# Batched cross-attention on one core: each score matmul of 128 weight columns becomes two of 64 that write partitions 0 to 63 and 64 to 127

## The chip, the cores and the metric

The kernel runs on one core of one Trainium2 chip. The metric is the device time of one execution in microseconds (us). Instructions run on TensorE (PE; its weight loads are listed as PEld), VectorE (DVE), ScalarE (ACT), GpSimd (POOL) and SyncE (SP, which here only issues DMAs).

## The reference

```python
# x: (64, 512, 512) float32, ctx_1024: (64, 77, 512) float32
scores = jnp.einsum('brd,bfd->brf', H_real, H_fake)
weights = jax.nn.softmax(scores, axis=-1)
context = jnp.einsum('brf,bfd->brd', weights, H_fake)
return H_real + context
```

H_real is x and H_fake is ctx_1024. There are 64 batches; in each, 512 rows attend to 77 keys of width 512, and the result is added to x.

## The kernel before

A batch is the unit of work. Its 512 rows are T = 4 tiles of P = 128, the width is C = 4 chunks of 128. x arrives transposed (width on the partitions) in `x_sb`, the keys in `ctxT_sb`; both have ten slots, and SP loads seven batches ahead, each time behind the store of the batch that used the slot (`step` of `block.sync`, L166 to L178).

On TensorE one step (`step`, L296) does four things in this order, each for its own batch:

- `turn_ctx(t - 1)`, L269: four transposes of 128 by 128 of the key columns into `ctx_ps`.
- `score(t)`, L249 to L261: for each of the four row tiles t and four chunks c, one float32 matmul with 128 weight columns (rows of x) and 77 moving columns (keys) into `scores`. The 16 matmuls accumulate in groups of four over c. The trace records each as two weight loads and two matmuls, so 32 pairs for a batch.
- `turn_probs(t - 1)`, L279: four transposes of the probabilities into `pT_ps`.
- `attend(t - 2)`, L292: eight matmuls of 128 weight columns and 512 moving columns, in float32r (the values are split by hand into a high and a low part), into four `context` banks.

The softmax around it: DVE takes the row maxima from `scores` (`find_max`, L403), ACT the exponentials and their sums (L343), DVE the reciprocals (L411), POOL the products (`normalise`, L218), and TensorE turns them. ACT copies the turned tiles out as high parts (L315), DVE subtracts for the low parts (`low_ctx`, `low_probs0`, `low_probs1`, all recorded at L377) and adds the context to x (`add`, L372), and SP stores.

The order on every engine is written out by hand; engines meet only through counting semaphores. The score matmuls need the batch loaded and, from the third batch on, the exponentials of two batches before (L254). The last of them raises `scores_ready`, for which `find_max` waits. The lines that set the order on TensorE are these:

```python
turn_ctx(Batch(i, t - 1))
score(Batch(i, t))
turn_probs(Batch(i, t - 1))
attend(Batch(i, t - 2))
```

Of the kernel before, what the change touches and what calls it, by code (L numbers as in the profile page):

```python
# [41 lines left out]
P = 128  # L42
UNROLL = 10
Q = 32
AHEAD = UNROLL - 3
DMA = 16
WARM = 12
# [14 lines left out]
def cross_attention(nc, xT, ctxT, outT):  # L62
    B, _, T, C, _ = xT.shape
    K = ctxT.shape[3]
    R = T * P
    Z = K - 2 * Q
    assert 0 < Z and 2 * Z <= Q and R == C * P
    assert UNROLL % 2 == 0 and 2 < AHEAD and C * R * 4 <= 4 * 2048

# [5 lines left out]
    with ExitStack() as stack:  # L75
        def sbuf(name, shape, dtype=F32):
            return stack.enter_context(nc.sbuf_tensor(name, shape, dtype))

        def psum(name, shape):
            return stack.enter_context(nc.psum_tensor(name, shape, F32))  # L80
# [4 lines left out]
        x_sb = [sbuf(f"x_sb{s}", [P, T, C, P]) for s in range(UNROLL)]  # L85
        ctxT_sb = [sbuf(f"ctxT_sb{s}", [P, C, K]) for s in range(UNROLL)]
# [13 lines left out]
        scores = [psum(f"scores{s}", [P, 512]) for s in range(2)]  # L100
# [33 lines left out]
        def tiles(bank):  # L134
            return bank[:, 0:T * K].rearrange("p (t k) -> p t k", t=T)

        def steps(engine, step, end, rounds=ROUNDS):

            for t in range(PEEL):
                step(0, t)  # L140
            with engine.Fori(0, rounds) as i:
                for u in range(UNROLL):
                    step(i, PEEL + u)
            for t in range(PEEL + rounds * UNROLL, end):
                step(0, t)
# [3 lines left out]
        @block.sync  # L149
        def _(sp):  # L150
            def load(b):
                sp.dma_start(ctxT_sb[b.slot][:], ctxT[b.index]).then_inc(ctx_loaded[b.slot], DMA)  # L152
                if b.offset > 0:
                    sp.dma_start(x_sb[b.slot][:], xT[b.index]).then_inc(x_loaded[b.slot], DMA)
                    return

                for t in range(T):
                    sp.dma_start(x_sb[0][:, t], xT[0, :, t]).then_inc(first_loaded[t] if t else x_loaded[0], DMA)  # L158

            def store_by_chunk(b):  # L160

                for c in range(C):
                    sp.wait_ge(chunk_added, b.index * C + c + 1)
                    sp.dma_start(outT[b.index, :, :, c], x_sb[b.slot][:, :, c]).then_inc(stored[b.slot], DMA)

            def step(i, t):  # L166
                if t >= B:
                    store_by_chunk(Batch(i, t - 2))
                elif t >= 2:
                    b = Batch(i, t - 2)  # L170

                    sp.wait_ge(chunk_added, b.index * C + C)
                    sp.dma_start(outT[b.index], x_sb[b.slot][:]).then_inc(stored[b.slot], DMA)
                if UNROLL <= t + AHEAD < B:
                    b = Batch(i, t + AHEAD)

                    sp.wait_ge(stored[b.slot], b.round * DMA)
                    load(b)  # L178

            for t in range(UNROLL):  # L180
                load(Batch(0, t))

            steps(sp, step, rounds=ROUNDS - 1, end=B + 2)

            for s in range(UNROLL):
                by_chunk = s in ((B - 2) % UNROLL, (B - 1) % UNROLL)
                stores = len(range(s, B, UNROLL)) + (C - 1 if by_chunk else 0)
                sp.wait_ge(stored[s], stores * DMA)

        @block.gpsimd  # L190
        def _(pool):
# [6 lines left out]
            def arrange_ctx(b):  # L198

                cols, source = ctx_cols[b.parity], ctxT_sb[b.slot]  # L200
                nc.gpsimd.tensor_copy(cols[:, :, 0:K], source[:])  # L201
                nc.gpsimd.tensor_copy(cols[:, :, K:K + Z], source[:, :, 2 * Q:K])  # L202
                nc.gpsimd.tensor_copy(cols[:, :, 3 * Q:P], source[:, :, 0:Q]).then_inc(ctx_cols_ready, 1)  # L203

# [7 lines left out]
            def normalise(b):  # L212

                scale = inv_sum[b.parity][:].unsqueeze(2)
                for cols, keys in ((slice(0, K), slice(0, K)), (slice(K, K + Z), slice(2 * Q, K)),
                                   (slice(3 * Q, P), slice(0, Q))):
                    source = exps[b.parity][:, :, keys]
# [20 lines left out]
        @block.tensor  # L238
        def _(pe):

            pe.wait_ge(ones_ready, 1)
            for n in range(WARM):
                nc.tensor.matmul(context[n % C][:], ones[:, 0:P], ones[:], start=True, stop=True)  # L243

            pe.wait_ge(identity_ready, 1)

            pe.wait_ge(pads_zeroed, 6)

            def score(b):  # L249
                pe.wait_ge(ctx_loaded[b.slot], b.round * DMA + DMA)  # L250
                pe.wait_ge(x_loaded[b.slot], b.round * DMA + DMA)
                if b.offset >= 2:

                    pe.wait_ge(exps_ready, b.index - 1)  # L254
                for t in range(T):
                    if b.offset == 0 and t > 0:
                        pe.wait_ge(first_loaded[t], DMA)
                    for c in range(C):
                        last = nc.tensor.matmul(tiles(scores[b.parity])[:, t, :], x_sb[b.slot][:, t, c, :],  # L259
                                                ctxT_sb[b.slot][:, c, :], start=(c == 0), stop=(c == C - 1))  # L260
                last.then_inc(scores_ready, 1)  # L261

            def turn_ctx(b):
                pe.wait_ge(ctx_cols_ready, b.index + 1)
                if b.offset >= 1:

                    pe.wait_ge(ctx_low_ready, b.index)
                for c in range(C):
                    last = nc.tensor.transpose(ctx_ps[:, c * P:(c + 1) * P], ctx_cols[b.parity][:, c, :],  # L269
                                               identity[:])  # L270
                last.then_inc(ctx_turned, 1)

            def turn_probs(b):
                pe.wait_ge(probs_ready, b.index + 1)
                if b.offset >= 1:

                    pe.wait_ge(probs_stacked, b.index)
                for t in range(T):
                    last = nc.tensor.transpose(pT_ps[:, t * P:(t + 1) * P], probs[b.parity][:, t, :],  # L279
                                               identity[:])  # L280
                last.then_inc(probs_turned, 1)

            def attend(b):

                pe.wait_ge(ctx_low_ready, b.index + 1)
                pe.wait_ge(probs_stacked, b.index + 1)
                for c in range(C):
                    if b.offset >= 1:

                        pe.wait_ge(chunk_added, b.index * C - C + c + 1)  # L290
                    for n in range(2):
                        last = nc.tensor.matmul(context[c][:], ctx[b.parity][n][:, c * P:(c + 1) * P],  # L292
                                                pT[b.parity][n][:], start=(n == 0), stop=(n == 1))
                    last.then_inc(context_ready, 1)

            def step(i, t):  # L296
                if t >= 1:
                    turn_ctx(Batch(i, t - 1))
                score(Batch(i, t))
                if t >= 1:  # L300
                    turn_probs(Batch(i, t - 1))
                if t >= 2:
                    attend(Batch(i, t - 2))

            steps(pe, step, end=B)
            turn_ctx(Batch(0, B - 1))
            attend(Batch(0, B - 2))
            turn_probs(Batch(0, B - 1))
            attend(Batch(0, B - 1))
# [163 lines left out]
```

## Time and profile before

| What | Value |
|---|---|
| Median of 3 runs | 418.63 us (418.45 to 418.92) |
| The profiled execution's own time | 418.99 us |
| Its span, first to last instruction | 417.2 us |
| PE busy | 405.4 us, 97% of the span |
| PEld busy | 378.5 us, 91% |
| DVE busy | 345.1 us, 83% |
| ACT busy | 224.9 us, 54% |
| POOL busy | 134.4 us, 32% |
| Moved by DMA | 144.45 MB, 346 GB/s on average |
| Mean granted TensorE clock | 0.997 of full speed |

Busy shares are averages over the span. PE counts the time in which some matmul is under way; matmuls overlap, so a busy PE is not one at its peak, and the mean time of one matmul is longer than the distance between two. For throughput the distance from start to start counts.

### The profile page before, as it was taken

How to read it: one execution, taken by the hardware profiler on the slowest of the kernel's cores; microseconds unless marked ns; L12 is line 12 of the kernel's file. 1: busy time of each engine (PE TensorE's matmuls, PEld its weight loads, DVE VectorE, ACT ScalarE, POOL GpSimd, SP SyncE). 2: the span in 40 equal slices, each digit the busy share in tenths (PEclk: the TensorE clock that was granted, in tenths of full speed). 3: DMA queues.
4: the chain of work that ended last, by engine and by line, in shares of the span. 5: the costliest groups of instructions: out<-in, count | busy, mean ns of one | idle time of the engine just before them, and what ended most of it. 6: DMA issues, size and time to landing. Idle time of an engine off the chain costs nothing.

```text
span 417.2 us, 9946 instructions
## 1 busy us (share of the span) xinstructions
PE 405.4 (97%) x3084; PEld 378.5 (91%) x3084; DVE 345.1 (83%) x583; ACT 224.9 (54%) x769; POOL 134.4 (32%) x390
## 2 busy tenths in 40 slices
PE   8999999999999999999999999999999999999992
PEld 7999999999999999999999999999999999999971
DVE  2488888888888888888888888888888888888885
ACT  1655555555655655655655655655655645645651
POOL 1432432432432432432432432342342332342330
PEclk9999999999999999999999999999999999999998
DMA  7999999999999999999999999999999999964438
GB/s 262 420 410 340 384 422 421 379 375 341 389 350 348 385 361 340 387 349 354 382 357 342 382 355 348 378 357 348 376 357 356 369 367 351 374 245 185 201 126 277
DMA packets 32027, 144.45 MB, mean 346 GB/s; under 512 B 3216, under 2 KB 15504, under 8 KB 16016
## 3 DMA queue, kind: packets, MB, share of 16 engines
q1 hardware_dynamic: 32016, 144.32, 93.6%
q8 instruction: 5, 0.08, 0.1%
q14 instruction: 6, 0.05, 0.0%
HBM read 77.20 MB, written 67.11 MB: 346 GB/s over the span
## 4 chain that ended last, share of the span: by engine, by line
PE 94%; DMA 2%; DVE 1%; SPq 1%; issue 0%; ACT 0%; DVEq 0%
PE scores L259 53%; PE context L292 28%; PE pT_ps L279 7%; PE ctx_ps L269 6%; DMA x_sb<-xT 2%; DVE x_sb L372 1%; DVE pT L377 1%; SPq L158 0%; ACT pT L315 0%; SPq L152 0%; DVEq L75 0%; DVE inv_sum L411 0%
## 5 line engine op out<-in xcount | busy, mean ns | idle before, releaser
L259 PE MATMUL scores<-ctxT_sb,x_sb 128*128 128x77 f32 x2048 | 236.5, 274 | 1.0 <-DMA x_sb<-xT 1.0
L259 PEld LDWEIGHTS scores<-ctxT_sb,x_sb 128*128 128x128 f32 x2048 | 233.8, 192 | 1.3 <-issue 1.2
L372 DVE TENSOR_TENSOR x_sb<-context,x_sb 128x512 f32<-128x512 f32 x256 | 170.6, 689 | 29.6 <-PE context L292 25.5
L315 ACT ACTIVATE pT<-pT_ps 128x512 fp32r<-128x512 f32 (+1 forms) x128 | 76.3, 596 | 174.6 <-DVE pT L377 95.6
L218 POOL TENSOR_TENSOR probs<-exps,inv_sum 128x308 f32<-128x308 f32 (+2 forms) x192 | 83.0, 461 | 267.6 <-DVE inv_sum L411 267.6
L292 PE MATMUL context<-pT,ctx 128*128 128x512 f32 x512 | 133.5, 403 | 3.7 <-DVE x_sb L372 3.7
L292 PEld LDWEIGHTS context<-pT,ctx 128*128 128x128 f32 x512 | 91.2, 189 | 20.7 <-issue 4.1
L377 DVE TENSOR_TENSOR pT<-pT_ps,pT 64x512 fp32r<-64x512 f32 (+1 forms) x128 | 88.4, 691 | 5.1 <-ACT pT L315 1.2
L343 ACT ACTIVATE exps<-scores,neg_max 128x77 f32<-128x77 f32 x256 | 79.4, 331 | 8.4 <-DVE neg_max L403 8.4
L315 ACT ACTIVATE ctx<-ctx_ps 128x512 fp32r<-128x512 f32 (+1 forms) x128 | 75.0, 586 | 0.7
L377 DVE TENSOR_TENSOR ctx<-ctx_ps,ctx 77x512 fp32r<-77x512 f32 x64 | 43.9, 686 | 19.3 <-ACT ctx L315 19.3
L343 ACT ACTIVATION_READ_ACCUMULATOR exps<-scores,neg_max 128x1 f32 x256 | 54.7, 214 | 0.0
L269 PEld LDWEIGHTS ctx_ps<-identity,ctx_cols 128*128 128x128 f32 x256 | 31.5, 140 | 8.1
L279 PE MATMUL pT_ps<-identity,probs 128*128 128x128 f32 x256 | 38.5, 273 | 0.0
L269 PE MATMUL ctx_ps<-identity,ctx_cols 128*128 128x128 f32 x256 | 38.2, 271 | 0.0
L403 DVE TENSOR_REDUCE neg_max<-scores 128x4 f32<-128x308 f32 x64 | 30.6, 479 | 8.7 <-PE scores L259 8.4
L279 PEld LDWEIGHTS pT_ps<-identity,probs 128*128 128x128 f32 x256 | 30.1, 151 | 0.1
L201 POOL COPY ctx_cols<-ctxT_sb 128x308 f32<-128x308 f32 x64 | 28.5, 445 | 1.6 <-DMA ctxT_sb<-ctxT 1.6
L203 POOL COPY ctx_cols<-ctxT_sb 128x128 f32<-128x128 f32 x64 | 18.9, 296 | 0.0
L202 POOL COPY ctx_cols<-ctxT_sb 128x52 f32<-128x52 f32 x64 | 14.6, 229 | 0.0
L411 DVE RECIPROCAL inv_sum<-row_sum 128x4 f32<-128x4 f32 x64 | 11.4, 178 | 3.4 <-ACT exps L343 1.4
L243 PE MATMUL context<-ones 128*128 128x512 f32 x12 | 4.9, 580 | 1.5 <-DVE ones L363 1.5
(12 smaller groups left out, 7.5 us busy)
## 6 DMA issues: line engine op xcount, KB each, us to landing
x_sb<-xT SPq DMA_DIRECT2D x63, 1024.0 KB, 6.6
outT<-x_sb SPq DMA_DIRECT2D x62, 1024.0 KB, 4.7
ctxT_sb<-ctxT SPq DMA_DIRECT2D x64, 154.0 KB, 4.6
outT<-x_sb SPq DMA_DIRECT2D x8, 256.0 KB, 3.5
x_sb<-xT SPq DMA_DIRECT2D x4, 256.0 KB, 4.9
```

What stands on the lines that cost most here:

```text
L201: nc.gpsimd.tensor_copy(cols[:, :, 0:K], source[:])
L203: nc.gpsimd.tensor_copy(cols[:, :, 3 * Q:P], source[:, :, 0:Q]).then_inc(ctx_cols_ready, 1)
L218: last = nc.gpsimd.tensor_tensor(probs[b.parity][:, :, cols], source, scale.to_broadcast(list(source.shape)), ALU.mult)
L259: last = nc.tensor.matmul(tiles(scores[b.parity])[:, t, :], x_sb[b.slot][:, t, c, :], ctxT_sb[b.slot][:, c, :], start=(c == 0), stop=(c == ...
L269: last = nc.tensor.transpose(ctx_ps[:, c * P:(c + 1) * P], ctx_cols[b.parity][:, c, :], identity[:])
L279: last = nc.tensor.transpose(pT_ps[:, t * P:(t + 1) * P], probs[b.parity][:, t, :], identity[:])
L292: last = nc.tensor.matmul(context[c][:], ctx[b.parity][n][:, c * P:(c + 1) * P], pT[b.parity][n][:], start=(n == 0), stop=(n == 1))
L315: return nc.scalar.activation(out, in_, ACT.Copy)
L343: last = nc.scalar.activation(exps[s][:, r, :], tiles(scores[s])[:, r, :], ACT.Exp, bias=neg_max[s][:, r:r + 1], accum_out=row_sum[s][:, r ...
L372: nc.vector.tensor_tensor(x, context[c][:].rearrange("p (t r) -> p t r", t=T), x, ALU.add).then_inc(chunk_added, 1)
L377: return nc.vector.tensor_tensor(out, value, high.bitcast(F32), ALU.subtract)
L403: nc.vector.tensor_reduce(neg_max[b.parity][:], tiles(scores[b.parity]), AX.X, ALU.max, negate=True).then_inc(neg_max_ready, 1)
```

## The change

The loop over the chunks gets an inner loop over two slices h of 64: columns 0 to 63 and 64 to 127 of the weights, which are rows of x, and the same partitions of `scores`. The moving operand is whole and is streamed once for each half. The numbers that come out are the same. Nothing else is touched; the semaphore is raised by the last of the 32 matmuls. All lines below move by one to three, so the score matmul is line 261 instead of 259, the transposes are lines 271 and 281, and the context matmul is line 294.

```diff
+H = 64
...
                     for c in range(C):
-                        last = nc.tensor.matmul(tiles(scores[b.parity])[:, t, :], x_sb[b.slot][:, t, c, :],
-                                                ctxT_sb[b.slot][:, c, :], start=(c == 0), stop=(c == C - 1))
+                        for h in (slice(0, H), slice(H, P)):
+                            last = nc.tensor.matmul(tiles(scores[b.parity])[h, t, :], x_sb[b.slot][:, t, c, h],
+                                                    ctxT_sb[b.slot][:, c, :], start=(c == 0), stop=(c == C - 1))
```

The order on TensorE at the head of the repeated loop, one step of it, before the change (`ISA` and `REGISTER_ALU` rows are waits and counter arithmetic):

```order
L269 MATMUL ctx_ps<-identity,ctx_cols 128x128 x4
L250 ISA
L259 MATMUL scores<-ctxT_sb,x_sb 128x77 x16
L279 MATMUL pT_ps<-identity,probs 128x128 x4
L290 ISA
L292 MATMUL context<-pT_0,ctx_0 128x512
L292 MATMUL context<-pT_1,ctx_1 128x512
```

The same place on TensorE with the change:

```order
L271 MATMUL ctx_ps<-identity,ctx_cols 128x128 x4
L251 ISA
L261 MATMUL scores<-ctxT_sb,x_sb 64x77 x32
L281 MATMUL pT_ps<-identity,probs 128x128 x4
L292 ISA
L294 MATMUL context<-pT_0,ctx_0 128x512
L294 MATMUL context<-pT_1,ctx_1 128x512
```

Nothing changes its place: 16 matmuls that fill 128 partitions have become 32 that fill 64, between the same transposes. The other engines' rows are the same but for line numbers.

## Rows read from the trace of the kernel before

**Rows 1.** The page: busy time by engine; DMA; the chain that ended last.
```profile
PE 405.4 (97%) x3084; PEld 378.5 (91%) x3084; DVE 345.1 (83%) x583; ACT 224.9 (54%) x769; POOL 134.4 (32%) x390
...
PE 94%; DMA 2%; DVE 1%; SPq 1%; issue 0%; ACT 0%; DVEq 0%
PE scores L259 53%; PE context L292 28%; PE pT_ps L279 7%; PE ctx_ps L269 6%; DMA x_sb<-xT 2%; DVE x_sb L372 1%; DVE pT L377 1%; SPq L158 0%; ACT pT L315 0%; SPq L152 0%; DVEq L75 0%; DVE inv_sum L411 0%
```

**Rows 2.** Groups of instructions, PE and PEld: busy us, mean ns | idle before.
```profile
L259 PE MATMUL scores<-ctxT_sb,x_sb 128*128 128x77 f32 x2048 | 236.5, 274 | 1.0 <-DMA x_sb<-xT 1.0
L259 PEld LDWEIGHTS scores<-ctxT_sb,x_sb 128*128 128x128 f32 x2048 | 233.8, 192 | 1.3 <-issue 1.2
...
L269 PEld LDWEIGHTS ctx_ps<-identity,ctx_cols 128*128 128x128 f32 x256 | 31.5, 140 | 8.1
...
L269 PE MATMUL ctx_ps<-identity,ctx_cols 128*128 128x128 f32 x256 | 38.2, 271 | 0.0
```

**Rows 3.** Timeline of PE and PEld, one score stage and its neighbours: start, length.
```profile
202.58 0.60 PE L269 MATMUL ctx_ps<-identity,ctx_cols 128*128 128x128 f32 x4
...
202.90 3.65 PEld L259 LDWEIGHTS scores<-ctxT_sb,x_sb 128*128 128x128 f32 x32
203.01 3.69 PE L259 MATMUL scores<-ctxT_sb,x_sb 128*128 128x77 f32 x32
...
206.54 0.60 PE L279 MATMUL pT_ps<-identity,probs 128*128 128x128 f32 x4
```

**Rows 4.** Timeline, short windows: the first score matmul; the first context matmul.
```profile
203.01 0.23 PE L259 MATMUL scores<-ctxT_sb,x_sb 128*128 128x77 f32 x1
...
200.63 0.19 PEld L292 LDWEIGHTS context<-pT,ctx 128*128 128x128 f32 x1
200.66 0.48 PE L292 MATMUL context<-pT,ctx 128*128 128x512 f32 x1
```

**Rows 5.** Line 259 alone: shortest/median/longest ns.
```profile
L259 PE MATMUL scores<-ctxT_sb,x_sb x2048: 229/275/305, 6.2 to 399.9; 128*128 128x77 f32 x187
```

**Rows 6.** Timeline, the softmax loop around the transposes of the probabilities.
```profile
200.30 0.60 PE L279 MATMUL pT_ps<-identity,probs 128*128 128x128 f32 x4
...
200.94 0.60 ACT L315 ACTIVATE pT<-pT_ps 128x512 fp32r<-128x512 f32 x1 [1.20 <-PE pT_ps L279]
...
202.13 0.69 DVE L377 TENSOR_TENSOR pT<-pT_ps,pT 64x512 fp32r<-64x512 f32 x1
...
204.30 0.18 DVE L411 RECIPROCAL inv_sum<-row_sum 128x4 f32<-128x4 f32 x1
...
204.56 1.30 POOL L218 TENSOR_TENSOR probs<-exps,inv_sum 128x308 f32<-128x308 f32 x3 [4.15 <-DVE inv_sum L411]
```

**Rows 7.** Busy by stretch of one batch: PE, PEld, DVE, ACT, POOL, PEclk, DMA share, GB/s.
```profile
53.68:59.92 6.24, 6.24 (x51) 5.86 (x49) 5.38 (x10) 3.49 (x12) 2.09 (x6) 1.00 1.01 423
...
197.20:203.44 6.24, 6.24 (x51) 5.86 (x49) 5.37 (x10) 3.49 (x12) 2.09 (x6) 1.00 1.00 363
```

**Rows 8.** Waits of the DMA queue's own engine, SP.
```profile
SPq L173 <- DVE x_sb L372: 249.9, 61, 7.5
SPq L152 <- DMA outT<-x_sb: 16.0, 7, 5.8
```

## The prediction

> **What bounds the kernel now.** I read the page first, for busy time and the chain, then the groups of TensorE, then the timeline of one batch, then the loop through the other engines, and last the DMA.
>
> TensorE bounds it. It is busy 97% of the span, and 94% of the chain that ended last is its work; the score matmuls alone are 53% of that chain [rows 1]. They wait for nothing but 1.0 us at the start [rows 2]. A batch takes 6.24 us in steady state and TensorE is busy all of it, at full granted clock [rows 7]. Any change in the time of the score stage therefore goes into the end one for one, until another engine becomes late.
>
> What sets the pace inside the score stage? In one batch 32 matmuls take 3.69 us [rows 3]. Less the last one's own 0.275 us [rows 5], 31 distances from start to start are 3.415 us, which is **110 ns for each pair** of weight load and matmul. A pair has two costs: loading 128 weight columns, and streaming 77 moving columns. To tell which one counts I use the transposes. They stream 128 columns and stand 110 ns apart: four in 0.60 us, less 0.271 for the last, over three [rows 2, 3]. Their weight load is recorded at 140 ns against 192 for the scores [rows 2], so their load is the lighter one and their 110 ns are stream. That is 0.86 ns a column, and 77 columns would take 66 ns. The scores stand 110 ns apart all the same, so 44 ns of each pair are not stream. The first score matmul of a batch, which finds its weights in place, took 0.23 us [rows 4] and the median one 0.275 [rows 5]: the same 45 ns, spent in waiting for weights. The score stage is thus bound by loading weights, at 110 ns for 128 columns.
>
> **The change, part by part.** The 1024 score matmuls (64 batches of 16) are two recorded pairs each, 2048 in all [rows 2]. After the change there are 2048 matmuls and 4096 pairs.
>
> (a) The weight load. Each pair loads 64 columns instead of 128. In proportion that is 55 ns. The total of weights loaded doesn't change: four loads of 55 ns take 220 ns, what two of 110 take now. By itself this neither gains nor loses.
>
> The Trainium skill (TensorE: Matmul & The Clock Gate, section LDWEIGHTS) states the time of a load as its columns over 1.2 GHz, an estimate of 107 ns for 128 columns and 53 for 64. The 110 ns found above bear this out to within a few ns, and by it the four loads would take 213 ns.
>
> (b) The stream. Each half streams all 77 keys, so this work doubles: four streams of 66 ns, 264 ns in place of 132. Before, the stream hid under the load. Now a load of 55 ns is shorter than a stream of 66 ns. The matmuls come in the order low half high part, low half low part, upper half high part, upper half low part: two pairs that use the same 64 columns of the array, then two that use the others. Within the same 64 columns the second stream can't begin before the first has ended: 66 ns. From one half to the other I take it that the streams may overlap, since they use different columns, and that the loads, which one engine row shows one after another, set the distance: 55 ns. One old matmul then costs 66 + 55 + 66 + 55 = 242 ns instead of 220. That is 22 ns for each of 1024, **+22.5 us**. No row of before has two matmuls in different columns of the array, so I bound it: all four at the load's 55 ns give +0; all four at the stream's 66 ns give 264, +44 ns, +45 us; two streams truly beside each other, with their loads too, give 132 ns and some issue, about 140 in all, -80 ns. I take the middle, since loads in a row and streams in a row are what the trace has.
>
> (c) Going from the whole array to half of it and back. The stage stands between transposes that use all 128 columns, so there are two borders in each batch, 128 in the kernel. If TensorE has to empty at a border, the last transpose of 0.271 us [rows 2] is awaited to its end instead of being followed after 0.110, which is 0.16 us; then the first load of 0.055 us lies open, and from the sum goes the distance of 0.110 that is paid today: about 0.11 us a border. Bounds: nothing (today the matmul of context starts 0.03 us after its load's start, right behind the transposes [rows 4]), and a whole matmul's 0.23 us [rows 4]. I take 0.11, **+14 us**; the ends are 0 and +29.
>
> The Trainium skill (TensorEngine Tiling, section Key Properties) says that a change of tiling mode drains the TensorE. That is the rule that speaks against this change; without it the term would be 0 and the sum 14 us lower. No row of the kernel before shows such a border.
>
> (d) Instructions. TensorE issues 64 pairs a batch more or less back to back in place of 32. A pair can be issued in 0.03 us: load at 200.63, matmul at 200.66 [rows 4]. At four pairs for one old matmul this needs 120 ns, under the 242. Nothing is added. If that cover went and each pair cost what it does now, it would be the third rival.
>
> (e) The other engines. The score tile is complete when the last of 32 matmuls ends, and the semaphore sits there. VectorE's maximum starts behind it as before. With a longer TensorE step VectorE (5.38 us a batch), ScalarE (3.49) and GpSimd (2.09) [rows 7] wait longer and cost nothing. SP waits for the added chunks, 249.9 us in all, not for transfers [rows 8], so loads stay ahead.
>
> **Sum**: the profiled execution's own 418.99 us + 22.5 + 14 = 455.5. The median of the runs is 0.4 us below that execution. I say **455 us**.
>
> **The rivals.**
>
> First, both halves really run beside each other, loads and streams. For it: the two halves use different columns of the array and different partitions, and nothing in the data ties them. Against: in the rows the loads of one stage stand one after another, 32 in 3.65 us [rows 3]. Price: 140 instead of 220 ns saves 80 ns times 16, 1.28 us a batch, and TensorE would need 4.96 us. Then something else is late. The loop through the softmax: transposes of the probabilities end at 200.90, ScalarE copies from 200.94, VectorE subtracts from 202.13, its reciprocal ends at 204.48, GpSimd's products at 205.86 [rows 6]; then 0.05 of hand-over, my guess, and the transposes' 0.60 give 206.5. That loop needs 5.6 us. VectorE alone needs 5.38. The DMA has 2.25 MB a batch (144.45 MB over 64) and has done 423 GB/s in one stretch [rows 7], which is 5.3 us. The loop ends last: 0.64 us a batch is saved, over some 62 batches 40 us, so **379 us**; with the borders of (c) it is the same, as they fit in the 0.64 us left over on TensorE.
> The Trainium skill (TensorEngine Tiling, section Key Properties) states that different tiles can execute weight loads and matmuls in parallel; it is this rival's rule. Nothing in the rows of before can show it.
>
> Second, streams never overlap: 264 ns, +45 us, with the borders' 14: **478 us**. For it: every matmul of the trace starts at least a stream behind the one before. Against: each of them used the same columns.
>
> Third, a pair costs 110 ns whatever its columns are, because the load or its issue has a fixed price. Four pairs are 440 ns, +220 ns for each of 1024, +225 us: **644 us**. The 0.03 us of [rows 4] and the transposes' lighter load speak against.
>
> Fourth, the change does nothing to the time: the four loads of 55 ns set the pace throughout and borders are free. **419 us**.
>
> **How the numbers follow.** Forecast 0.36, the two halves side by side 0.30, streams in a row 0.17, fixed price 0.09, no change 0.08. The forecast's own range is 424 to 470 us (22.5 us and 14 us, each with half its bounds). The range for all leaves out the fixed price and a little of the ends: from 370 (below the first rival's 379 by what DMA at its best and a shorter loop would give) to 490 (the second rival with the borders' upper price, rounded down). Cases of both signs hold much of the chance, hence its width. Less than 0.2% is what a measurement of this kernel can't tell from no change. Faster is the first rival and a part of the fourth with it, 0.32; the same 0.05; slower, the rest, 0.63.
>
> **What would show it.** In the profile after: 4096 pairs at line 261, 64 in each batch. Forecast: a stage of 64 matmuls lasts about 3.9 us, distances alternate between about 66 and 55 ns, the matmul after a border starts about 0.2 us behind the last transpose, a batch takes 6.8 us and TensorE stays busy. First rival: the stage lasts about 2.4 us with starts a few ns apart, weight loads overlap in the record, a batch takes 5.6 us, and the transposes of the probabilities begin to wait for GpSimd. Second: all distances 66 ns or more. Third: 110 ns. The forecast is wrong if the score stage is shorter than 3.5 us or longer than 4.5, or if the time is moved by a wait on another engine.

## The result and the profile after

The changed kernel takes **382.82 us** (median of 4 runs, 382.47 to 383.9) against 418.77 us for the kernel before beside it. The ratio is 0.915, with a 95% interval of 0.913 to 0.917: 36 us faster. The forecast was 455 us. The first rival, both halves side by side, had 379.

The page of the changed kernel, its busy times, DMA and chain, which answer to [rows 1]:

```profile
PE 343.5 (90%) x5132; PEld 294.9 (77%) x5132; DVE 336.5 (88%) x583; ACT 230.0 (60%) x769; POOL 134.1 (35%) x390
...
q1 hardware_dynamic: 32016, 144.32, 99.3%
...
issue 65%; POOL 24%; PE 3%; DVE 2%; DMA 2%; POOLq 1%; SPq 1%; ACT 0%; DVEq 0%
```

TensorE had 94% of the chain before; now it has 3%. The page puts 65% to "issue", time in which it sees no wait, so it doesn't name what bounds the kernel now; the experiments have to. Two engines have come close to the whole span: VectorE at 88%, and the 16 DMA engines, whose packets take 99.3% of it.

The groups of TensorE that answer to [rows 2]:

```profile
L261 PE MATMUL scores<-ctxT_sb,x_sb 128*64 128x77 f32 x4096 | 152.3, 231 | 1.4 <-DMA x_sb<-xT 1.4
L261 PEld LDWEIGHTS scores<-ctxT_sb,x_sb 128*64 128x64 f32 x4096 | 142.3, 136 | 12.8 <-issue 12.8
...
L281 PE MATMUL pT_ps<-identity,probs 128*128 128x128 f32 x256 | 41.9, 286 | 26.6 <-POOL probs L219 26.6
```

The count is the one foretold, 4096. Twice as many matmuls are busy for 152.3 us instead of 236.5, and the transposes of the probabilities now wait for GpSimd.

The timeline of PE, PEld and DVE over one batch, which answers to [rows 3]:

```profile
201.58 0.60 PE L271 MATMUL ctx_ps<-identity,ctx_cols 128*128 128x128 f32 x4
...
202.10 2.22 PEld L261 LDWEIGHTS scores<-ctxT_sb,x_sb 128*64 128x64 f32 x64 [0.17 <-issue]
202.10 2.38 PE L261 MATMUL scores<-ctxT_sb,x_sb 128*64 128x77 f32 x64
202.58 0.69 DVE L379 TENSOR_TENSOR pT<-pT_ps,pT 32x512 fp32r<-32x512 f32 x1
203.30 0.18 DVE L413 RECIPROCAL inv_sum<-row_sum 128x4 f32<-128x4 f32 x1
203.30 0.59 ACT L317 ACTIVATE pT<-pT_ps 77x512 fp32r<-77x512 f32 x1 [1.44 <-DVE pT L379]
203.51 1.29 DVE L374 TENSOR_TENSOR x_sb<-context,x_sb 128x512 f32<-128x512 f32 x2
203.56 1.29 POOL L219 TENSOR_TENSOR probs<-exps,inv_sum 128x308 f32<-128x308 f32 x3 [3.58 <-DVE inv_sum L413]
203.79 1.18 ACT L317 ACTIVATE ctx<-ctx_ps 128x512 fp32r<-128x512 f32 x2
...
204.91 0.66 PE L281 MATMUL pT_ps<-identity,probs 128*128 128x128 f32 x4 [0.42 <-POOL probs L219]
205.08 0.69 DVE L379 TENSOR_TENSOR ctx<-ctx_ps,ctx 77x512 fp32r<-77x512 f32 x1 [0.28 <-ACT ctx L317]
```

The score stage lasts 2.38 us instead of 3.69, and does twice the streams. Less the last matmul's 0.23 us, 63 distances are 2.15 us: 34 ns a matmul, 137 ns for one old matmul instead of 220. A short window at the start of the same stage shows how they stand:

```profile
202.10 0.14 PEld L261 LDWEIGHTS scores<-ctxT_sb,x_sb 128*64 128x64 f32 x2 [0.17 <-issue]
202.10 0.29 PE L261 MATMUL scores<-ctxT_sb,x_sb 128*64 128x77 f32 x2
```

Two matmuls of 0.28 us each are over after 0.29: they start about 7 ns apart. So do the two weight loads, of 0.13 us each as recorded, over after 0.14. The whole stage goes in such twos, some 7 ns within a two and on average 68 ns from one two to the next. That is one stream of 77 columns for two halves of the array.

The other part of the reading is what ends a batch. It takes 5.66 us now, from 6.24. The stage's starts, first to last, span 1.27 us less, yet only 0.58 us a batch is saved. The balance is 0.09 us at the border into the stage, 0.06 us in the transposes of the probabilities, and 0.54 us between the stage's last start and the first of those transposes, most of it the wait for GpSimd.

### The profile page after: what moved, and what is told of

The parts are those of the page before. It is cut to its first block, busy times and chain, and to the rows that moved or that the text cites. A ratio compares the mean times of both kernels' runs of the same rounds, so it can differ in the third digit from the quotient of the medians.

```text
span 382.1 us, 14042 instructions
## 1 busy us (share of the span) xinstructions
PE 343.5 (90%) x5132; PEld 294.9 (77%) x5132; DVE 336.5 (88%) x583; ACT 230.0 (60%) x769; POOL 134.1 (35%) x390
## 3 DMA queue, kind: packets, MB, share of 16 engines
q1 hardware_dynamic: 32016, 144.32, 99.3%
## 4 chain that ended last, share of the span: by engine, by line
issue 65%; POOL 24%; PE 3%; DVE 2%; DMA 2%; POOLq 1%; SPq 1%; ACT 0%; DVEq 0%
POOL probs L219 12%; POOL ctx_cols L202 6%; POOL ctx_cols L204 4%; POOL ctx_cols L203 3%; DMA x_sb<-xT 2%; PE context L294 2%; DVE pT L379 1%; DVE x_sb L374 1%; PE scores L261 1%; PE pT_ps L281 1%; POOLq L209 1%; ACT pT L317 0%; SPq L159 0%; SPq L153 0%; DVE inv_sum L413 0%
## 5 line engine op out<-in xcount | busy, mean ns | idle before, releaser
L261 PE MATMUL scores<-ctxT_sb,x_sb 128*64 128x77 f32 x4096 | 152.3, 231 | 1.4 <-DMA x_sb<-xT 1.4
L261 PEld LDWEIGHTS scores<-ctxT_sb,x_sb 128*64 128x64 f32 x4096 | 142.3, 136 | 12.8 <-issue 12.8
L294 PE MATMUL context<-pT,ctx 128*128 128x512 f32 x512 | 135.4, 407 | 3.7 <-DVE x_sb L374 3.7
L294 PEld LDWEIGHTS context<-pT,ctx 128*128 128x128 f32 x512 | 92.3, 191 | 21.1 <-issue 4.1
L281 PE MATMUL pT_ps<-identity,probs 128*128 128x128 f32 x256 | 41.9, 286 | 26.6 <-POOL probs L219 26.6
L281 PEld LDWEIGHTS pT_ps<-identity,probs 128*128 128x128 f32 x256 | 26.9, 140 | 36.5 <-POOL probs L219 36.2
L345 ACT ACTIVATION_READ_ACCUMULATOR exps<-scores,neg_max 128x1 f32 x256 | 52.3, 204 | 0.0
L405 DVE TENSOR_REDUCE neg_max<-scores 128x4 f32<-128x308 f32 x64 | 29.8, 465 | 7.1 <-PE scores L261 7.1
```

What stands on the lines that cost most here:

```text
L261: last = nc.tensor.matmul(tiles(scores[b.parity])[h, t, :], x_sb[b.slot][:, t, c, h], ctxT_sb[b.slot][:, c, :], start=(c == 0), stop=(c == ...
L345: last = nc.scalar.activation(exps[s][:, r, :], tiles(scores[s])[:, r, :], ACT.Exp, bias=neg_max[s][:, r:r + 1], accum_out=row_sum[s][:, r ...
L405: nc.vector.tensor_reduce(neg_max[b.parity][:], tiles(scores[b.parity]), AX.X, ALU.max, negate=True).then_inc(neg_max_ready, 1)
```

## The experiments

The theory that these runs test: the halves of the array work side by side, both in loading and in streaming, and the changed kernel is then bound elsewhere. The main rival: what overlaps are the two recorded parts of one float32 matmul, whichever columns it has.

**Both halves in the same columns** (same_half).

```diff
-                            last = nc.tensor.matmul(tiles(scores[b.parity])[h, t, :], x_sb[b.slot][:, t, c, h],
+                            last = nc.tensor.matmul(tiles(scores[b.parity])[0:H, t, :], x_sb[b.slot][:, t, c, h],
```

The start and stop flags follow: the first of the eight matmuls of a row tile now starts the sum and the last ends it.

> Theory: the gain comes from the two halves of the array working side by side. Here both halves of the weights go to columns 0 to 63 (partitions 64 to 127 of the scores hold a constant from the warm-up; half the rows' scores are left out, and the other half sums both). Then all 64 streams of a batch stand about 66 ns apart, a stage takes about 4.4 us, the batch 6.9 to 7.0 us, the time 450 to 470 us. Rival: the two recorded parts of one float32 matmul run side by side as soon as it has 64 weight columns, whichever these are; then the starts stay a few ns apart in twos and the time stays near 383 us.

Measured: 486.92 us, ratio 1.163 (1.161 to 1.165). The stage:

```profile
200.36 4.51 PE L261 MATMUL scores<-ctxT_sb,x_sb 128*64 128x77 f32 x64
```

That is (4.51 - 0.23) / 63 = 68 ns from start to start, 272 ns for an old matmul. With the same count of instructions, of the same sizes, only in the same columns, the gain turns into a loss of 68 us. The rival falls: the gain is that of different columns. The time is above the expected 450 to 470 because I had put a batch at 7.0 us; it took 7.31, by the stage's 0.86 us more, both borders and slower transposes behind the stage.

**Halves outside the chunks** (half_outer).

```diff
-                    for c in range(C):
-                        for h in (slice(0, H), slice(H, P)):
+                    for h in (slice(0, H), slice(H, P)):
+                        for c in range(C):
```

> The loop over the halves goes outside the loop over the chunks: four matmuls of the lower half, then four of the upper. Theory, if only neighbours in the queue can overlap: in a group of 16 pairs only the one border of lower to upper overlaps, the stage takes near 4 us, TensorE bounds again, 430 to 450 us. Rival, if TensorE looks some pairs ahead or the two parts of one matmul are what overlaps: no change, 383 us.

Measured: 394.41 us, ratio 0.942 (0.941 to 0.944), between the two expectations. The stage in the timeline, and the chain by engine from the page:

```profile
202.61 3.04 PE L261 MATMUL scores<-ctxT_sb,x_sb 128*64 128x77 f32 x64
```

```profile
PE 93%; DMA 2%; DVE 2%; SPq 1%; issue 1%; ACT 0%; POOL 0%; POOLq 0%
```

44.6 ns a matmul, 178 ns an old matmul (137 side by side, 272 in a row). TensorE bounds again, with a stage of 3.04 us. It overlaps more than the one border of every 16 pairs, so it does take matmuls of the other half ahead of waiting ones, but not across all eight pairs. The starts show it directly: the first four of a stage stand alone, 66 to 119 ns apart, and the fifth and sixth start 5 or 6 ns apart, in all 64 batches, although the first eight in program order all belong to the lower half. The order of issue is worth 12 us here: neighbours in the queue should lie in different columns.

**Fewer keys in the kernel before, and in the changed one** (before_38, after_38). The score matmuls stream 38 keys instead of 77, so a stream can't be what sets their distance.

```diff
-                                                ctxT_sb[b.slot][:, c, :], start=(c == 0), stop=(c == C - 1))
+                                                ctxT_sb[b.slot][:, c, 0:38], start=(c == 0), stop=(c == C - 1))
```

The scores written are cut to `0:38` likewise, and the warm-up matmuls write the score banks too, in these two kernels and in same_half, so that what is left out holds a constant.

> The kernel before with only 38 of 77 keys streamed in the score matmuls (scores of the other 39 keys are left out, a constant stands there). Theory: the stage is bound by loading 128 weight columns, so the pairs stay about 110 ns apart and the time stays 417 to 419 us. Rival: the stream counts: spacing near 55 ns, the stage 1.8 us, the time falls towards 380 us.

> The changed kernel with only 38 of 77 keys streamed (the other keys' scores are left out). Theory: two streams side by side now take 33 ns, less than a load of 64 columns, so the distance between groups of two shows that load: about 55 ns if the loads of the two halves run side by side, 110 ns if they are one after the other. Rival, nothing but streams counts: about 33 ns. The time stays near 380 us in all cases but that of 110 ns, since the softmax loop sets it.

Measured, one execution each: 464.26 us and 389.7 us. The stage of each, before_38 first:

```profile
99.86 3.66 PE L259 MATMUL scores<-ctxT_sb,x_sb 128*128 128x38 f32 x32
```

```profile
100.27 2.06 PE L261 MATMUL scores<-ctxT_sb,x_sb 128*64 128x38 f32 x64
```

With half the keys the full-width matmuls stand (3.66 - 0.28) / 31 = 109 ns apart, as before: the stage was bound by loading 128 columns, and the reading that all of the prediction rests on holds. In the changed kernel a two comes every 2 x (2.06 - 0.23) / 63 = 58 ns, half of that. So 64 columns load in at most 58 ns, and the loads of the two halves run side by side; one after the other, at 55 ns each, they would need 110. That a load might take only half of those 58 ns, one after the other, is ruled out by the weight loads' own starts: they too come in twos, 5 to 7 ns apart. And in same_half, where the columns are the same, the first two loads of a stage start 55 ns apart. With 77 keys the stream of 66 ns is longer, and 68 is what one sees.

The time of before_38 was a miss, 464 us where 417 to 419 were expected. At full clock its stage and its batch are as long as before, but the granted clock falls again and again: after a slow start, 22 of the batches take 7.85 us and the others 6.26. Two windows of before_38, whose columns are PE, PEld, DVE, ACT, POOL, PEclk, DMA share, GB/s:

```profile
61.00:66.00 5.00, 5.00 (x26) 4.29 (x25) 3.60 (x7) 1.91 (x10) 0.18 (x1) 0.66 0.98 343
...
100.00:103.50 3.50, 3.50 (x35) 3.50 (x34) 2.76 (x5) 1.67 (x3) 2.09 (x6) 1.00 0.72 300
```

A mean of 0.66 in the first is a mix of full clock (2.4 GHz) and half clock (1.2 GHz); the mean of the execution is 0.887. In the first, which holds transposes and context matmuls, the eight context matmuls take 3.35 us instead of 2.10. TensorE pauses neither before nor in it (from 12 to 440 us it is busy all of the time). Why the clock fell in before_38, whereas after_38 kept 0.988, I did not test, and each is a single execution. after_38 in turn took 7 us more than the changed kernel: its batches are 5.66 us up to the forty-eighth and 5.8 on average from there, which I did not look into.

**Quarters** (quarters): four matmuls of 32 columns.

```diff
-                        for h in (slice(0, H), slice(H, P)):
+                        for h in [slice(q, q + Q) for q in range(0, P, Q)]:
```

> Four matmuls of 32 weight columns in four different column groups in place of two of 64. Theory: streams of 66 ns in each group, four groups side by side; one old matmul still costs two streams, 137 ns, since each issue costs about 6 ns (eight are 48, under the 137): the stage stays at 2.4 us and the time at 383 us. Rival: loads or issue begin to count (eight pairs at 28 ns, the shortest load to matmul distance seen before, are 224 ns): stage 3.6 us, 400 to 420 us.

Measured: 465.92 us, ratio 1.112 (1.110 to 1.114). The array does what the theory says where it is fed: the stage of 128 matmuls at 66.12 lasts 2.37 us, as the one of halves. Soon after, it isn't fed:

```profile
66.12 2.37 PE L261 MATMUL scores<-ctxT_sb,x_sb 128*32 128x77 f32 x128
...
84.34 2.35 PE L261 MATMUL scores<-ctxT_sb,x_sb 128*32 128x77 f32 x125
90.50 0.32 PE L261 MATMUL scores<-ctxT_sb,x_sb 128*32 128x77 f32 x3 [3.81 <-issue]
```

```profile
q8 instruction: 81, 1.33, 1.1%
```

A pause of 3.8 us near the end of a stage, released by nothing but issue, and 81 packets of instructions (the page's row for that queue: packets, MB, share); the changed kernel has 9:

```profile
q8 instruction: 9, 0.15, 0.1%
```

**Is it the loop body's length?** Two kernels with another number of slots and batches in the body, and a control.

```diff
-UNROLL = 10
+UNROLL = 6
```

> The kernel with quarters of 32 columns, the loop body six batches long instead of ten (six slots, loads three batches ahead). Theory: the stalls of up to 4.5 us in the quarters kernel come from fetching TensorE's instructions again in each round of a body that no longer fits what is kept near the engine (81 packets of instructions, 1.33 MB, against 9 and 0.15); with a body of 0.6 the length they don't recur, and the time is within 2% of the halves with six slots. Rival: the stalls come from issuing 256 instructions a batch at all; then they stay and the time is over 440 us.

> Control for the quarters with a short body: the changed kernel with six slots and a body of six batches, loads three ahead. 383 us if three batches ahead are enough, up to 400 if loads come late.

Measured: quarters_u6 532.41 us, ratio 1.269 (1.267 to 1.271), with 92 instruction packets; after_u6 405.42 us, ratio 0.969 (0.967 to 0.971), with 6. The expectation for the quarters was wrong: 0.6 of the body is still fetched again. The control missed too, 405 us where at most 400 was expected, at 6.04 us a batch on average; it still is 127 us faster than the quarters with the same six slots. The count of TensorE's loads and matmuls in a body (for each batch 32 for transposes and context, and 64, 128 or 256 for the scores) then suggested a limit: 960 (before) and 1600 (halves, ten batches) are fetched once; 1728 (quarters, six) and 2880 (quarters, ten) again and again. The same halves with twelve batches have 1920.

```diff
-UNROLL = 10
+UNROLL = 12
```

> The halves with twelve slots and a loop body of twelve batches: 1920 weight loads and matmuls of TensorE in the body, against 1600 with ten batches, which were fetched once, and 1728 and 2880 in the two kernels of quarters, which were fetched again in each round. Theory: what is kept near the engine has a limit in length between 1600 and 1728; this body is over it: more instruction packets (50 or more), stalls of up to some us, 390 us or more. Rival: the quarters stall for their 32 columns or for the 256 a batch; then there are some 10 packets and the time stays near 383 us.

Measured: 407.93 us, ratio 0.974 (0.966 to 0.982). Its row of instruction packets, and the border between two rounds of the loop:

```profile
q8 instruction: 46, 0.75, 0.7%
```

```profile
86.34 0.66 PE L281 MATMUL pT_ps<-identity,probs 128*128 128x128 f32 x4 [0.42 <-POOL probs L219]
...
93.21 0.65 PE L271 MATMUL ctx_ps<-identity,ctx_cols 128*128 128x128 f32 x4 [4.37 <-POOL ctx_cols L204]
93.79 4.00 PE L261 MATMUL scores<-ctxT_sb,x_sb 128*64 128x77 f32 x64
```

One such stop of 4 to 5 us at each return to the head, four in all, and a slower stage behind it: the granted clock is 0.57 on average in those 4.00 us. All other batches in the loop keep their 5.66 us. The packets' times fit: between 80 and 360 us the changed kernel fetched no packet of instructions and this one 34. So not the 32 columns but the length of TensorE's body counts: in this kernel 1600 loads and matmuls in it are free, 1728 (quarters) and 1920 (halves) are not. The changed kernel, with 1600, sits just under that edge. The row puts the stop down to GpSimd, which had finished long before; what TensorE lacked, by the packets, were its instructions.

**What bounds the changed kernel now?** First the reciprocal earlier, in both kernels (after_recip, before_recip).

```diff
+                invert_sum(Batch(i, t))
                 if t >= 2:
                     add(Batch(i, t - 2), 1)
                 if t >= 1:
                     low_probs1(Batch(i, t - 1))
-                invert_sum(Batch(i, t))
```

> The changed kernel with VectorE's reciprocal one step earlier, ahead of the second addition and the last subtraction. Theory: the loop from the transposes of the probabilities through ScalarE, VectorE and GpSimd bounds the changed kernel at 5.66 us a batch; the reciprocal then runs at about 202.0 instead of 203.3 in the batch shown, TensorE no longer waits for GpSimd, and VectorE (5.38 us) or the DMA (2.25 MB at about 420 GB/s, 5.35 us) comes next: 5.4 to 5.5 us a batch, 365 to 375 us. Rival: the DMA (share 99%) bounds already: no change, 383 us.

> The same earlier reciprocal in the kernel before. Theory: TensorE bounds there and never waits for GpSimd, so nothing: 418.8 us within 0.3%. Rival: the softmax loop counts there too, several us faster.

Measured: after_recip 397.57 us, ratio 0.951 (0.949 to 0.953), and so 15 us slower than the changed kernel; before_recip 418.91 us, ratio 0.999 (0.997 to 1.002), nothing. The theory that the loop through TensorE, softmax and GpSimd bounds the changed kernel falls: GpSimd got its sums sooner and the batch became longer, 5.91 us. TensorE's wait had moved to a copy of ScalarE; the group in after_recip:

```profile
L281 PE MATMUL pT_ps<-identity,probs 128*128 128x128 f32 x256 | 40.2, 280 | 41.8 <-ACT pT L317 40.9 <-POOL probs L219 0.8
```

Read again, the timeline of the changed kernel shows a ring of two engines without TensorE. VectorE's second subtraction ends at 203.27; ScalarE copies the probabilities (203.30) and the keys (203.79 to 204.97); VectorE subtracts for the keys from 205.08, and then, with no gap,

```profile
205.69 0.47 DVE L405 TENSOR_REDUCE neg_max<-scores 128x4 f32<-128x308 f32 x1
206.07 0.69 DVE L374 TENSOR_TENSOR x_sb<-context,x_sb 128x512 f32<-128x512 f32 x1
206.79 0.69 DVE L379 TENSOR_TENSOR pT<-pT_ps,pT 64x512 fp32r<-64x512 f32 x1
207.52 0.69 DVE L374 TENSOR_TENSOR x_sb<-context,x_sb 128x512 f32<-128x512 f32 x1
208.24 0.69 DVE L379 TENSOR_TENSOR pT<-pT_ps,pT 32x512 fp32r<-32x512 f32 x1
```

to the end of the next second subtraction at 208.93, 5.66 us after the last. The earlier reciprocal had put one more instruction of 0.18 us into that ring, and the batch had grown by 0.25 us. Taking one out is the test (after_ring), with a second kernel that also halves two additions (after_ring_lite).

```diff
+                if t >= 1:
+                    low_probs0(Batch(i, t - 1))
                 if t >= 2:
                     add(Batch(i, t - 2), 0)
-                if t >= 1:
-                    low_probs0(Batch(i, t - 1))
-                if t >= 2:
-                    add(Batch(i, t - 2), 1)
                 if t >= 1:
                     low_probs1(Batch(i, t - 1))
                 invert_sum(Batch(i, t))
                 if t >= 2:
-                    for c in range(2, C):
+                    for c in range(1, C):
                         add(Batch(i, t - 2), c)
```

> The changed kernel with another order on VectorE: maximum, first probability subtraction, first addition, second subtraction, reciprocal, then the other three additions. Theory, formed after the earlier reciprocal made it slower: the changed kernel is bound at 5.66 us a batch by a ring between ScalarE and VectorE (ScalarE's last copy of the probabilities and its two copies of the keys, 1.78 us with hand-overs, then VectorE's subtraction, maximum, two additions and two subtractions, 3.88 us). Taking one addition of 0.72 us out of the ring leaves VectorE's own 5.4 us a batch: some 62 times 0.25 us less, 365 to 371 us. Rival 1, the DMA (share 99%) is the bound: no change, 383 us. Rival 2, GpSimd's late products, for which TensorE waits, are: they come 0.72 us earlier too, so this run alone doesn't tell it from the theory, the run with fewer additions and the waits of TensorE do.

> The kernel with that order and with the additions of the third and fourth chunk done for half of the row tiles only (the other half of these chunks goes out as x without its context), which takes 0.54 us a batch off VectorE. If VectorE bounds the kernel with the new order, the batch falls below 5.4 us until the DMA's 2.25 MB at 423 GB/s, 5.33 us, or TensorE (5.66 less its wait of 0.42, 5.24 us) stops it: 360 to 366 us. If the DMA bounds already, no change against the kernel with the new order.

Measured: after_ring 384.11 us (median of 6), after_ring_lite 382.76 us, ratio 0.913 (0.911 to 0.915). Both missed what was expected, 365 to 371 and 360 to 366 us. Of after_ring's six executions four lie at 384 to 386 us, the others at 381.2 and 377.45; its ratio of 0.905 (0.902 to 0.909) rests on these two and is one per cent under the changed kernel's. At best the new order gains that much. But the starts of the score stages tell more than the total: in after_ring a batch took 5.27 us up to the thirty-second, and then 5.9 on average; in after_ring_lite 5.18 and then 5.9. after_ring's profiled execution took 385.3 us, one of the four; two windows of it:

```profile
60.00:120.00 60.00, 59.77 (x892) 51.42 (x890) 58.22 (x104) 41.13 (x139) 23.32 (x68) 1.00 1.02 410
240.00:300.00 60.00, 52.50 (x800) 45.62 (x800) 51.32 (x91) 34.92 (x120) 20.89 (x60) 1.00 1.01 372
```

At first the ring is shorter, TensorE is busy 59.8 of the 60 us and VectorE 58.2. In the second window TensorE is busy 52.5 of 60 us while the DMA's share stays at 1.01: by this reading the loads that ran ahead are used up. Relieving the DMA tells the two floors apart. Stores of three of four row tiles, 128 MB in all:

```diff
-                    sp.dma_start(outT[b.index], x_sb[b.slot][:]).then_inc(stored[b.slot], DMA)
+                    sp.dma_start(outT[b.index][:, 0:T - 1], x_sb[b.slot][:, 0:T - 1]).then_inc(stored[b.slot], DMA)
```

> The changed kernel with stores of three of the four row tiles only for all batches but the last two (a quarter of the output is left out), 128 MB moved instead of 144.5. Theory now: two floors lie close together in the changed kernel, the ring of ScalarE and VectorE at 5.66 us a batch and the DMA, whose packets take some 380 us in all. With the DMA relieved the ring is left: 5.66 us a batch as before, 375 to 382 us. Rival: the DMA sets it alone, then the time falls by the share of bytes, to 340 to 350 us.

> The same smaller stores with VectorE's order that takes an addition out of the ring. That kernel ran 5.27 us a batch for half the span and 5.9 after the loads had fallen behind. Theory: with the DMA relieved the 5.27 us hold to the end: 62 times 5.27 and some 22 us of start and end, 346 to 356 us. Rival: something else slows the second half; then it stays over 370 us.

Measured: after_store34 **382.47 us** (ratio 0.911, 0.905 to 0.917), ring_store34 **360.46 us** (ratio 0.860, 0.853 to 0.866). With 11% fewer bytes the changed kernel gains nothing, and its batches stay at 5.66 us: the ring sets its pace. With the shorter ring and the fewer bytes a batch takes 5.27 us to the end, though its start and end cost more than the 22 us I had put, so that it missed the upper end of 356 by 4. GpSimd's products also come earlier with the new order, but they did so in after_recip too, where the batch grew; so the shorter ring is what counts. And the same shorter ring with all bytes stops at 384, in its best execution at 377. So two floors lie within a few us: the ring at 382, and the DMA, whose packets take 99.3% of 382.1 us, 379 us. The changed kernel itself keeps to the ring: its batches are 5.66 us from the fifth to the last. The kernel before hinted at the other floor in a line that I had not used:

```profile
q1 hardware_dynamic: 32016, 144.32, 93.6%
```

93.6% of its span of 417.2 us are 390 us. As a floor that is 8 us too high, since the changed kernel moves the same bytes in 382.8: the packets' time isn't fixed by the bytes. By the same product it is 376 us in after_recip and 396 in same_half. It would have told of the floor, but only to within some 5%.

## Why the prediction was wrong, point by point

**What bounds the kernel**: right. Weight loads set the pace of the score stage. before_38 shows it: half the stream, the same 109 ns.

**(a) The load**: 55 ns for 64 columns was right in size (at most 58 measured, and 55 between the first two loads of same_half); that the total takes as long as before was wrong, since the two halves load at once.

**(b) The stream**: this is the step that failed. I priced an old matmul at 66 + 55 + 66 + 55 = 242 ns, with loads of the two halves one after another, and took +22.5 us. It takes 137 ns: two streams of 68 and nothing besides. The lower bound that the step itself named, "about 140 in all, -80 ns", is what came. I took the middle "since loads in a row and streams in a row are what the trace has", but every row of that trace was of matmuls in the same columns; same_half, 272 ns, shows what those rows could speak for, and no more. The assumed order of execution (both parts of one half, then both of the other) doesn't fit the record either, where the stage begins with two starts 7 ns apart, while same_half and half_outer begin with 118 ns. Whether the queue holds another order or TensorE takes the other half's matmul ahead, as it does in half_outer, the record doesn't tell. The rule of the Trainium skill (TensorEngine Tiling, section Key Properties), that different tiles can execute weight loads and matmuls in parallel, holds here with both its halves: 58 ns for two loads, 68 ns for two streams. It deserved more than its 0.30.

**(c) The borders**: there is a price, in the direction foretold and smaller; that TensorE empties at a border isn't shown. Into the stage the distance from the last transpose's start to the first score matmul's is 202 ns instead of 109; out of it, where nothing else is waited for (same_half), 160 instead of 112. That is 0.14 us a batch, 9 us in 64, where I had 14. Had the last transpose, recorded as 271 ns long, been awaited to its recorded end, the first distance would be 271 ns at least; these ends are modelled, so the row can't decide. The rule of the same section of the Trainium skill, that a change of mode drains TensorE, agrees with these distances in direction, and no run here tests it further. In the changed kernel they cost nothing, since TensorE waits anyway.

**(d) Instructions**: right that nothing is added at the array. The 0.03 us of a pair was too much, though: in quarters 128 pairs in 2.37 us are 17 ns each. What I didn't look at is the length of the loop body. It just fitted.

**(e) The other engines**: "With a longer TensorE step" they were to wait longer and cost nothing. The step was shorter, and the ring of ScalarE and VectorE bounds it.

**The first rival** gave 379 us against 382.8, with the right stage (2.4 us forecast, 2.38 measured) and batch (5.6 and 5.66), for a partly wrong reason. It named a loop through TensorE, softmax and GpSimd; after_recip refuted that. The ring is one of ScalarE and VectorE. Its DMA floor of 5.3 us a batch came from the best stretch, and the sustained one is about 5.9 us (379 us over 64 batches): after_ring ran into it.

**The second rival**, streams in a row, was priced at 478 and measures 487 when forced.

**The range**: half the bounds of (b) and (c) around the forecast give about 437 to 474 us, not 424 to 470. The measured time lies outside either, though inside the 370 to 490 given for all cases.

## What to carry to other kernels

Where matmuls are bound by loading weights and have few moving columns, split the weight columns over the two halves of the array's columns and issue the halves alternately: both loads and both streams run side by side. Four quarters gave no shorter stage here. Keep the body of a loop short enough that its instructions aren't fetched again. And before counting such a gain, look for the next floor: roughly, from share times span for the DMA, and from the rings between the other engines. A row can't bound what no instruction of its kind does, here matmuls in different columns.

## What the runs showed of the hardware that was not expected

- Streaming 38 keys instead of 77 for each load of 128 columns made the kernel slower, 464 instead of 419 us in one execution: the granted clock fell to half in some stretches (0.887 on average), while TensorE was busy all of the 428 us from 12 to 440. The cause is open.
- A loop body of 1600 loads and matmuls on TensorE was fetched once (9 packets of instructions, none between 80 and 360 us), 1728 or more again in each round (46 to 92 packets), with stops of up to 5 us.
- TensorE starts matmuls of other columns ahead of waiting ones, in part: 178 ns for an old matmul when the halves are four matmuls apart in the queue, 137 when they are neighbours.
